# Chunk 0's rotations picked by TensorE with a 0/1 matrix, and chunk 2 gathered later

### Which function is being tuned?

```python
e = jnp.stack([tbl_n[ids[:, n]] for n in range(32)], axis=1)      # (2048, 32, 32) f32
h = x = e
for W, b in ((W0, b0), (W1, b1), (W2, b2)):                        # O = 128, 128, 1
    z = relu(einsum('bhd,bmd,ohm->bod', h, x, W.reshape(O, H, 32)) + b[None, :, None])
    h, direct = z[:, :O // 2], z[:, O // 2:]                       # the last layer: direct = z
    directs.append(direct)
z = sum(concatenate(directs, axis=1), axis=-1)                     # (2048, 129)
h = relu(concatenate([z, dense_ctx], axis=1) @ W_top1 + b_top1)    # 145 -> 512
h = relu(h @ W_top2 + b_top2)                                      # 512 -> 256
y = h @ W_top3                                                     # 256 -> 1
```

### What was edited?

- ids are laid out so that a gather puts a sample's 32 fields on 32 neighbouring partitions (four groups of 32). For chunk 0 the gathered rows are cast and subtracted into a high and a low part, block by block, into two tiles of 128 x 512 that are zero elsewhere (xhi, xlo). TensorE multiplies them with seven 0/1 matrices (sel), and so writes the repeated fields, the four early rotations and the two operands of the remainder into PSUM: 14 matmuls.
- The products of L0 of chunk 0 read them from PSUM. ScalarE copies the rotations to XE for L1. Chunk 0's loads of xrepS, XE and XX are gone; that of XL stays, issued behind the writing of chunk 2's rows.
- GpSimd clears five buffers at the start, and makes the low parts of W1 (in two halves) and W0. Chunk 2's gathers come behind them and behind the landing of chunk 1's first XE load. Before, VectorE cleared and subtracted, and chunk 2's gathers came behind chunk 0's second XE load.
- W1 is loaded and cast in two halves; chunk 2's XX load is issued earlier.
- The 40 warm-up matmuls before the first product become 10, and 1 behind the picks; the 3 ahead of the spreading of h become 3 and 5 around it.

```diff
+        sel = (Phi[:, PART_RING - 2, :, :].rearrange("p t n -> p (t n)")[:, 0:SEL_TILES * 128]
+               .rearrange("p (t n) -> p t n", n=128))
+        xhi, xlo = Phi[:, PART_RING - 1, 0, :], Phi[:, PART_RING - 1, 1, :]
...
+            if x.q == 0 and x.u < 2:
+                return tile[:, 0, first:first + 2, :], picks_copied, x.u + 1
...
             sp.dma_start(ids_t[:, :], ids).then_inc(idx_loaded, 16)
             write_rows(0)
-            load_xrep(0)
-            load_early(0, (0,))
-            load_px(0)
-            load_early(0, (1,))
-            load_late(0)
             write_rows(1)
             load_xrep(1)
             load_early(1)
             load_px(1)
             write_rows(2)
+            load_late(0)
             load_early(2)
             load_xrep(2)
+            load_px(2)
             write_rows(3)
...
+            def weights_low():
+                for n, half in enumerate((1, 0)):
+                    pool.wait_ge(w1_loaded[half], 16)
+                    pool.wait_ge(w1_hi, n + 1)
+                    tiles = slice(8 * half, 8 * half + 8)
+                    nc.gpsimd.tensor_tensor(W1lo[:, tiles, :], W1f[:, tiles, :], W1hi[:, tiles, :].bitcast(F32),
+                                            ALU.subtract).then_inc(w_lo, 1)
+                pool.wait_ge(w0_sum, 1)
+                pool.wait_ge(w_hi, 1)
+                nc.gpsimd.tensor_tensor(W0lo[:, :, :], w0a, W0hi[:, :, :].bitcast(F32), ALU.subtract).then_inc(w_lo, 1)
+
+            for n, rows in enumerate((hT_rows[H:128, :], h1f_rows[H:128, :], W2f[H:128, :],
+                                      W0x[:, :, :].bitcast(F32), z2m[:, :, :, :, :])):
+                if n:
+                    pool.wait_ge(rows_cleared, n)
+                nc.gpsimd.memset(rows, 0.0).then_inc(rows_cleared, 1)
...
             for n in range(HEAD_GATHERS):
                 if n == 2 * GATHERS:
-                    pool.wait_ge(early_loaded[1][0], 16)
+                    weights_low()
+                    pool.wait_ge(early_loaded[0][1], 16)
                 gather(n)
...
+                elif x.q == 0:
+                    dve.wait_ge(xrep_copied, 1)
+                    dve.wait_ge(picked, x.u + 2)
+                    return (pP if x.u == 0 else hrep)[:, :, :], xrepS[:, :]
...
+                if step == -1:
+                    dve.wait_ge(px_copied, 1)
+                    dve.wait_ge(picked, 4)
+                    nc.vector.tensor_tensor(pz1[rows, 0, :], XX[rows, 0, :], pV[rows, :], ALU.mult).then_inc(px_made, 1)
+                    return
...
+            def first_x_high():
+                dve.wait_ge(xg_gathered[0], 16 * GATHERS)
+                dve.wait_ge(blocks_cleared, 1)
+                for copy in (2, 3):
+                    rows = slice(F * copy, F * copy + F)
+                    last = nc.vector.tensor_copy(xhi[rows, 128 * copy:128 * copy + 128], XG[rows, 0, :])
+                last.then_inc(xhi_made, 1)
+
+            def first_x_low():
+                dve.wait_ge(xhi_made, 2)
+                for copy in (2, 3, 0, 1):
+                    rows, columns = slice(F * copy, F * copy + F), slice(128 * copy, 128 * copy + 128)
+                    last = nc.vector.tensor_tensor(xlo[rows, columns], XG[rows, 0, :], xhi[rows, columns].bitcast(F32),
+                                                   ALU.subtract)
+                last.then_inc(xlo_made, 1)
...
+            act.wait_ge(w0_sum, 1)
+            nc.scalar.copy(W0hi[:, :, :], w0a).then_inc(w_hi, 1)
+            act.wait_ge(sel_loaded, 16)
+            nc.scalar.copy(sel.rearrange("p t n -> p (t n)"), sel_f).then_inc(sel_ready, 1)
             act.wait_ge(w0_sum, 3)
-            nc.scalar.copy(W0hi[:, :, :], w0a).then_inc(w_hi, 1)
             nc.scalar.copy(W0xhi[:, :], w0x[:, 2, :]).then_inc(w_hi, 1)
-            act.wait_ge(w1_loaded, 16)
-            nc.scalar.copy(W1hi[:, :, :], W1f[:, :, :]).then_inc(w_hi, 1)
+
+            def w1_high(half):
+                act.wait_ge(w1_loaded[half], 16)
+                tiles = slice(8 * half, 8 * half + 8)
+                nc.scalar.copy(W1hi[:, tiles, :], W1f[:, tiles, :]).then_inc(w1_hi, 1)
+
+            act.wait_ge(blocks_cleared, 1)
+            act.wait_ge(xg_gathered[0], 16 * GATHERS)
+            for copy in range(2):
+                rows = slice(F * copy, F * copy + F)
+                last = nc.scalar.copy(xhi[rows, 128 * copy:128 * copy + 128], XG[rows, 0, :])
+            last.then_inc(xhi_made, 1)
+            act.wait_ge(picked, 1)
+            nc.scalar.copy(xrepS[:, :], pz1[:, 0, :]).then_inc(xrep_copied, 1)
+            rows = px_rows(0)
+            act.wait_ge(picked, 4)
+            act.wait_ge(zeroed, 1)
+            nc.scalar.copy(XX[rows, 0, :], pz1[rows, 1, :]).then_inc(px_copied, 1)
+            w1_high(1)
+
+            def keep_picks(u):
+                act.wait_ge(made, slot_of(0, "L0", u).made)
+                nc.scalar.copy(XE[:, 0, 2 * u:2 * u + 2, :], (pP, hrep)[u][:, :, :]).then_inc(picks_copied, 1)
...
+            def warm_up_behind(n):
+                for _ in range(n):
+                    nc.tensor.matmul(pV[:, :], W0hi[:, 0, :], W0hi[:, :, :].rearrange("p t n -> p (t n)"),
+                                     start=True, stop=True)
+
+            def pick_first():
+                tiles = [(SEL_X, pz1[:, 0, :]), (0, pP[:, 0, :]), (1, pP[:, 1, :]), (2, hrep[:, 0, :]),
+                         (3, hrep[:, 1, :]), (SEL_PX, pz1[:, 1, :]), (SEL_PX + 1, pV[:, :])]
+                pe.wait_ge(sel_ready, 1)
+                pe.wait_ge(xhi_made, 2)
+                for t, to in tiles[:3]:
+                    nc.tensor.matmul(to, sel[:, t, :], xhi, start=True, stop=False)
+                pe.wait_ge(xlo_made, 1)
+                for t, to in tiles[:3]:
+                    last = nc.tensor.matmul(to, sel[:, t, :], xlo, start=False, stop=True)
+                    if t != 0:
+                        last.then_inc(picked, 1)
+                for t, to in tiles[3:]:
+                    nc.tensor.matmul(to, sel[:, t, :], xhi, start=True, stop=False)
+                    last = nc.tensor.matmul(to, sel[:, t, :], xlo, start=False, stop=True)
+                    if t in (3, SEL_PX + 1):
+                        last.then_inc(picked, 1)
...
             pe.wait_ge(w_hi, 1)
-            warm_up(WARM_UP)
-            pe.wait_ge(w_lo, 2)
-            pe.wait_ge(w_hi, 2)
+            warm_up(WARM_UP[0])
+            pick_first()
+            warm_up(WARM_UP[1])
...
-                        warm_up(WARM_UP_AGAIN)
+                        warm_up_behind(WARM_UP[2])
                         spread_first_h()
+                        warm_up_behind(WARM_UP[3])
...
+    px = np.arange(128) - px_rows(0).start
+    px = np.where((px >= 0) & (px < PX_LOADED), px, -F)[:, None]
+    px = np.where(px >= 0, (px + np.array([0, SHIFT_HALF])) % F, F)
+    chosen = np.concatenate([m[:, :W0_TILES], i, px], axis=1)
+    sel = (np.arange(128)[:, None, None] % F == chosen.T[None, :, :]).astype(np.float32).reshape(128, -1)
```

More of the change, by code:

```diff
@@ L28 @@
 W0_TILES, W1_TILES, W2_TILES = 4, 16, QUAD
+SEL_TILES, SEL_X, SEL_PX = W0_TILES + 3, W0_TILES, W0_TILES + 1
 STREAM = [("L0", 0, 0), ("L0", 1, 0)] + [("L1", 2 * late + j, half) for late in range(2) for half in range(2)
@@ L67 @@
 PX_ROWS, PX_LOADED = 2 * F, F + F // 2
-WARM_UP, WARM_UP_AGAIN = 40, 3
+WARM_UP = 10, 1, 3, 5
 TOP_LOAD_STEP = 2
@@ L257, in build @@
         y, y_last = xrepS[0:1, 0:MLP_BLOCKS[0][1]], xrepS[0:1, MLP_BLOCKS[0][1]:B]
+        sel_f = wt2[:, :, :].rearrange("p k n -> p (k n)")[:, 0:SEL_TILES * 128]
         w0a, w0b = (hid1[:, 2 * n:2 * n + 2, :].rearrange("p k n -> p (k n)").rearrange("p (t n) -> p t n", n=128)
@@ L269, in build @@
         idx_loaded, idx_ready, spread_loaded = sem("idx_loaded"), sem("idx_ready"), sem("spread_loaded")
-        w0_loaded, w1_loaded, w2_loaded, consts_loaded = (sem("w0_loaded"), sem("w1_loaded"), sem("w2_loaded"),
+        w0_loaded, w1_loaded, w2_loaded, consts_loaded = (sem("w0_loaded"), [sem(f"w1_loaded{half}") for half in range(2)], sem("w2_loaded"),
                                                           sem("consts_loaded"))
@@ L274, in build @@
         w0_sum, w_hi, w_lo, zeroed = sem("w0_sum"), sem("w_hi"), sem("w_lo"), sem("zeroed")
+        w1_hi = sem("w1_hi")
+        sel_loaded, sel_ready = sem("sel_loaded"), sem("sel_ready")
+        blocks_cleared, rows_cleared = sem("blocks_cleared"), sem("rows_cleared")
+        xhi_made, xlo_made, picked = sem("xhi_made"), sem("xlo_made"), sem("picked")
+        xrep_copied, px_copied, picks_copied = sem("xrep_copied"), sem("px_copied"), sem("picks_copied")
+        w0x_made, w2_lo = sem("w0x_made"), sem("w2_lo")
         xg_gathered = [sem(f"xg_gathered{q}") for q in range(QUAD)]
@@ L302, in rotations_of, with loads_of, px_at @@
             first = 2 * (x.u % 2)
-            return tile[:, x.q % ring, first:first + 2, :], loaded[x.q % ring], 16 * (x.q // ring + 1)
```

(104 more changed lines are left out.)

20 lines of the change are left out of this document (3 added, 17 removed).

### What does the profiler show before the change?

The page is one execution under the profiler, slowest core; times in us unless marked ns, Lnnn a source line. Parts: engine busy times, 40 slices in busy tenths (PEclk is TensorE's granted clock), DMA queues, the critical chain, the costliest instruction groups (busy, mean ns, idle before and its releaser), DMA issues.

```text
span 317.2 us, 3452 instructions; the slowest of 8 cores (310.2 to 317.2 us)
## 1 busy us (share of the span) xinstructions
PE 296.6 (93%) x1035; PEld 188.6 (59%) x1035; DVE 261.2 (82%) x262; ACT 181.6 (57%) x252; POOL 222.5 (70%) x133
## 2 busy tenths in 40 slices
PE   0696599999999999999999999999999999999997
PEld 0562145555666566666665656656666767666766
DVE  3825395989999999599997999699999996988452
ACT  2301143745686677576764675476777777755532
POOL 3817740597698979768977789776979996973500
PEclk9999769999999999999999999999999999999999
DMA  7394687778398959693888458735875748070000
GB/s 185 100 255 117 167 216 187 240 173 283 75 314 189 290 123 322 143 300 77 250 243 262 117 206 232 250 134 148 273 205 216 209 166 227 2 195 12 1 2 0
DMA packets 25895, 56.36 MB, mean 178 GB/s; under 512 B 5235, under 2 KB 11140, under 8 KB 23700
## 3 DMA queue, kind: packets, MB, share of 16 engines
q1 hardware_dynamic: 23172, 53.35, 57.1%
q0 software_dynamic: 2048, 1.05, 2.9%
q10 hardware_dynamic: 656, 1.74, 2.0%
HBM read 46.16 MB, written 2.10 MB: 152 GB/s over the span
## 4 chain that ended last, share of the span: by engine, by line
PE 62%; DMA 18%; DVE 6%; issue 4%; SPq 3%; POOL 3%; ACT 3%; DVEq 0%; ACTq 0%
PE pz L836 25%; DMA XX<-x 11%; PE pz L846 10%; PE pz L830 10%; PE pz L831 10%; DVE P L506 3%; DMA XG<-in_table,ids_t 3%; POOL XG L449 3%; DVE pP L521 2%; DMA hrepS<-hT_rows 2%; SPq L380 2%; DMA ids_t<-in_ids 1%; ACT hT_rows L686 1%; SPq L369 1%; PE pz L854 1%
## 5 line engine op out<-in xcount | busy, mean ns | idle before, releaser
L456 POOL TENSOR_TENSOR Plo<-P,Phi 128x1024 fp32r<-128x1024 f32 x65 | 156.8, 2422 | 52.0 <-ACT Phi L657 51.2
L836 PE MATMUL pz<-P,W1f 128*128 128x512 f32 x228 | 108.1, 600 | 1.4 <-DVE P L506 1.4
L657 ACT CAST Phi<-P 128x1024 fp32r<-128x1024 f32 x69 | 72.1, 1047 | 38.8 <-DVE P L506 29.6
L449 POOL DMA_INDIRECT XG<-in_table,ids_t x64 | 65.5, 1023 | 23.6 <-issue 10.4
L506 DVE TENSOR_TENSOR P<-XE,hrep 128x1024 f32<-128x1024 f32 x61 | 71.6, 1211 | 3.8 <-PE hrep L862 3.5
L830 PE MATMUL pz<-Phi,W1lo 128*128 128x512 f32 x142 | 69.1, 486 | 1.4 <-ACT Phi L657 1.4
L836 PEld LDWEIGHTS pz<-P,W1f 128*128 128x128 f32 x228 | 43.6, 191 | 37.5 <-issue 32.5
L506 DVE TENSOR_TENSOR P<-XL,hrep 128x1024 f32<-128x1024 f32 x49 | 58.3, 1212 | 1.5 <-DMA XL<-x 1.5
L831 PE MATMUL pz<-Phi,W1hi 128*128 128x512 f32 x142 | 56.1, 395 | 0.0
L506 DVE TENSOR_TENSOR P<-XE,pz 128x1024 f32<-128x1024 f32 x30 | 35.4, 1218 | 13.1 <-PE pz L846 5.8
L846 PE MATMUL pz<-Plo,W1hi 128*128 128x512 f32 x142 | 45.7, 420 | 0.0
(11 more groups left out here) (106 smaller groups left out, 279.5 us busy)
## 6 DMA issues: line engine op xcount, KB each, us to landing
XE<-x SPq DMA_DIRECT2D x32, 512.0 KB, 8.7
XL<-x SPq DMA_DIRECT2D x16, 1024.0 KB, 7.5
hrepS<-hT_rows SPq DMA_DIRECT2D x30, 256.0 KB, 4.3
xrepS<-x SPq DMA_DIRECT2D x16, 256.0 KB, 8.5
XX<-x SPq DMA_DIRECT2D x16, 192.0 KB, 6.0
x<-XG SPq DMA_DIRECT2D x32, 64.0 KB, 6.9
W1f<-in_w ACTq DMA_DIRECT2D x1, 1024.0 KB, 8.2
XG<-in_table,ids_t POOLq DMA_INDIRECT x64, 5.5
```

Of the source, the lines that this page charges most:

```text
L449: nc.gpsimd.indirect_dma_start(XG[:, c, D * b:D * b + D], None, table, bass.IndirectOffsetOnAxis(ap=idx[:, n:n + 1], axis=0)).then_inc(xg_ ...
L456: nc.gpsimd.tensor_tensor(Plo[:, r, :, :], products_at(x), Phi[:, r, :, :].bitcast(F32), ALU.subtract).then_inc(low_g, 1)
L657: nc.scalar.copy(Phi[:, (x.part - 1) % PART_RING, :, :], products_at(x)).then_inc(hi_ready, 1)
L836: last = nc.tensor.matmul(acc, whole_w[:, first + t, :], whole[:, t, :], start=begins and t == 0, stop=t == 1 and x.kind == "L1" and x is ...
```

### What were the times without the change?

| | |
|---|---|
| time, median of 3 runs | 320.34 us (318.79 to 321.98) |
| the profiled execution's own time | 319.04 us |
| its span on the slowest core | 317.2 us |
| PE busy | 296.6 us (93%) |
| DVE / ACT / POOL busy | 261.2 / 181.6 / 222.5 us |
| first / last gather of chunk 0 issued | 4.83 / 8.73 us |
| XL load of chunk 0 issued | 16.21 us |
| XL and XE load, median from issue to landing | 7.5 and 8.7 us |
| cast of one product, ACT | 1.05 us |
| low part of one product, POOL | 2.42 us |

### What did the forecast say?

TensorE was taken to bound the kernel once filled, so only the first 46 us could yield. Of chunk 1's 9 us lead 2.6 survive the late load, less a low clock; the sum was 320.3 less 2, or 318.3 us, range 314.0 to 322.5.

### What happened to the run time?

Run time went up by 1.2%.

| | before | after |
|---|---|---|
| time, median of 9 runs | 320.34 us | 323.69 us |
| ratio, with 95% interval | | 1.0116 (1.0078 to 1.0154) |
| mean span of the 8 cores, all counted runs | 314.1 us (16 runs taken with the experiments) | 317.9 us (9 runs) |
| slowest core of the profiled run | 317.2 us | 320.6 us |

The changed kernel is 1.2% slower.

The account below looks back on a forecast made before the run.

Parts of the forecast that it names:

- the lead: Start of the kernel: without chunk 0's loads, layer 1 begins 5.7 us earlier (about 25 us), chunk 1 9 us earlier (about 30.5).
- the late load: Chunk 0's late load, behind chunk 2's rows: issued at 34.5 us, landed about 41.5, product and cast to 43.5; 2.6 us won.
- GpSimd's part: Ahead of the late load: low parts (about 6 us) and chunk 1's first load put chunk 2's gathers at 27 to 32 us.
- where the kernel before stood: At chunk 0's late rotations: before the change, product begun at 42.44 us and taken up by TensorE at 46.09 us.
- the price of what follows: Behind the new gap of some 6 us: a low-clock stretch on TensorE takes back one or two of the 2.6 us won.
- The way to slower that was named: Chunk 2's gathers land slowly (9 us), late load at 47 us, TensorE restarts at 49 us at half clock: 325 us.

### Why the prediction missed

**What was forecast.** Layer 0 of chunk 1 about 9 us earlier, most of it given back at the late rotations of chunk 0, 2 us kept: 318.3 us, in a range of 314.0 to 322.5 us. Measured were 323.69 us, 1.2% slower than before (ratio 1.0116, 1.0078 to 1.0154).

**The main cause.** The lead cannot pass chunk 2's gathers, and those now begin at 30.1 us. In GpSimd's order they stand behind the low parts of the weights, done at 29.95 us, and behind the landing of chunk 1's first XE load. So the twelve gathers of chunks 2 to 4 run from 30.1 to 44.4 us, where they ran from 24.0 to 39.7 us, and chunk 2's rows are written no sooner than before (from 35.5 us for 35.2, mean of the 8 cores). Chunk 0's late load, the first low part of a product, the load of W2 and the next h all stand behind some of these gathers. With chunk 2's four gathers put first, no wait for that load, and the low parts of the weights behind them, the kernel took 318.50 us (ratio 0.9962, 0.9921 to 1.0004), and the mean span of the cores fell from 317.9 to 311.7 us. With the late load alone put forward it took 320.32 us (mean 315.9), and TensorE stood for 8.0 us all the same, for GpSimd's low part. Behind the wait the changed kernel lost a further 3.0 us, to a low clock and a late W2, as told below.

The Trainium skill, "GPSIMD Engine Reference", section "8. Key points", says that GpSimd is the only engine to use for gathers. The trace agrees in that all 64 are there; what is put ahead of them delays every chunk behind.

**Right: the lead.** Chunk 0 without its loads was forecast to start at 17.5 us and layer 1 at 25 us; they started at 18.9 and 27.0 us. Chunk 1 followed at 32.5 us, forecast 30.5. Over the cores the lead at the end of layer 0 of chunk 1 was 7.8 us.

**Right in kind, wrong in size: the late load.** GpSimd's part was forecast to make it leave at 34.5 us and its product and cast to be done at 43.5 us. It left at 37.3 us, the product began at 44.5 us, and TensorE took it up at 46.9 us on the slowest core, 3.4 us later than forecast. The term that was mis-sized is GpSimd's: its low parts were put at about 6 us of work and its first gather at 27 us. The work is 6.0 us, but GpSimd also stood 4.98 and 3.33 us for ScalarE's two casts of W1, and the first gather left at 30.1 us. Some of that comes from layer 0 of chunk 0, which began 1.4 us late: the second cast stands behind that layer's outputs in ScalarE's order.

**Wrong: where the kernel before stood.** The prediction has TensorE take up the late rotations at 46.09 us before the change, and so wins 2.6 us. That matmul belongs to a product on early rotations; the late rotations were taken up at 48.33 us. By its own 43.5 us the prediction should have won 4.8 us there. Measured, the slowest core won 1.4 us (46.91 for 48.33), and the mean of the cores 0.2 us (45.5 for 45.7). With the right row its sum would have come out some 2 us lower, and so further from the measured time.

**Wrong: the price of what follows.** This is the step that turned a gain into a loss. The low clock was counted as one or two of the 2.6 us won, which would have left at most 1.6, and yet the sum subtracted 2. And it had nothing behind the gap but the clock. Measured, the stretch from the late rotations to the end of layer 0 of chunk 2 grew by 3.0 us, from 10.5 to 13.5 us (mean of the 8 cores). From 46 to 50 us the clock was 0.50, which is the level of 1.2 GHz; in the kernel before it was 1.00 there. The matmuls that pick chunk 0's rotations show the levels in one row: at 16.35 and 16.78 us two of them start 0.43 us apart, at 18.19 and 18.43 us 0.24 us. The Trainium skill, "TensorE: Matmul & The Clock Gate", section "Wait — 56ns, not 53.3ns?", gives 426.7 and 215.7 ns for 512 columns; the trace agrees with the first and is some 0.02 us above the second. But the clock was only a part of it: with 30 matmuls that kept it at 1.00 up to 54 us the kernel took 323.34 us, no less. There chunk 2's products waited for ScalarE's work behind the cast of W2, which began at 53.05 us (48.90 in the kernel before), TensorE stood 3.4 us, and the clock fell in that gap. In the changed kernel W2 is loaded at 45.3 us, before it was at 41.7 us (mean of the 8 cores). With the matmuls and W2 loaded early the stretch took 10.5 us, as before the change, and the kernel 321.04 us. These 2.7 us are the term that the sum did not have. Removing the clock's part alone shows nothing; W2's part alone was not tried.

**Missing: GpSimd's low part.** The sum followed the gathers to the rows of chunk 2 and stopped there. The eight gathers behind them, and the low part that TensorE needs from GpSimd right after them, are in no term. In the changed kernel this wait hides behind the late load's: the low part comes at 46.8 us. It came out when the late load was put forward.

**The way to slower that was named** (gathers that land only after 9 us, the late load at 47 us, TensorE back at 49 us at half clock, 325 us) happened in its last part only: TensorE did come back at half clock. But the last of chunk 2's gathers began at 33.76 us, its rows were being written at 36.06 us, and the late rotations were used at 44.5 us. The time came near it by another way.

What stays open: how much of GpSimd's delay is the low parts and how much the wait for chunk 1's first load, since the run that undid it took both away. The timeline has that load landed by 28.15 us, when its product starts, and the low parts done at 29.95 us. So, as read and not tried, dropping the wait alone would move nothing, and making the low parts later alone some 1.8 us; the rest of the way back to the 24.0 us of the kernel before is the wait. Open too is why some cores waited with ScalarE's copy when the gathers were put first.

### What carries over to other kernels?

A lead won at the start is worth what the slowest feeder allows two stages later: follow each in-order queue (here GpSimd's gathers and SyncE's loads) past the first item that matters, and list everything that stands behind the delayed one. When a fix brings nothing, look whether the wait has moved to another item of the same queue before the theory is dropped; here four different waits (the late load, a low part, W2, the next h) had one queue behind them. Work moved from a busy engine to one that "has time" takes that time out of whatever it issues next, and so does every wait that comes with it: GpSimd's 6.0 us of low parts brought 8.3 us of waiting for ScalarE.

### What did the runs show that was not expected?

- One cost hid another: keeping the clock up alone gave nothing clear of noise (323.34 for 323.69 us), keeping it up and loading W2 early 2.7 us.
- A gap filled with matmuls kept the clock at 1.00 for as long as it was filled; in the next gap, of 3.4 us, it was down to 0.64 over the following window.
- With four more gathers issued ahead of chunk 1's loads, the slowest of these took 7.5 us from issue to use in place of 6.8 (mean of cores 0 to 3, one profile each). In the kernel before, where the gathers stood behind chunk 0's loads, the last of a batch had taken 9.37 us to land.
